# Graph attention layer inside a four-layer stack: order of work at the seam of its two passes

**Profile.** How to read it: one execution, slowest core, us unless ns; L and a number is a source line. 1 busy time by engine, 2 the same in 40 slices (tenths; PEclk the granted TensorE clock), 3 DMA queues, 4 the chain that set the end, 5 groups by cost and what they waited for, 6 DMA issues and landing times.

```text
span 888.5 us, 9830 instructions
## 1 busy us (share of the span) xinstructions
PE 831.5 (94%) x3966; PEld 495.8 (56%) x3966; DVE 598.8 (67%) x941; ACT 515.7 (58%) x402; POOL 35.2 (4%) x40
## 2 busy tenths in 40 slices
PE   7899977999997999999989999989999999989995
PEld 3232212322244433332468876768888888878884
DVE  3889877976745766757994325676688687854233
ACT  4999999999954899998647521011011101135530
POOL 0000000011200000000030000000000000000000
PEclk9899999999996999999999999999999999999999
DMA  6777755443332287866000000000000000000001
GB/s 228 276 285 283 288 225 183 174 166 143 134 154 92 108 296 285 289 249 240 1 1 1 0 1 1 1 0 1 1 1 0 1 1 1 1 0 1 24 24 47
DMA packets 17803, 93.42 MB, mean 105 GB/s; under 512 B 1888, under 2 KB 7008, under 8 KB 7136
## 3 DMA queue, kind: packets, MB, share of 16 engines
q1 hardware_dynamic: 17216, 92.68, 27.7%
q10 hardware_dynamic: 544, 0.13, 0.1%
HBM read 57.16 MB, written 35.65 MB: 104 GB/s over the span
## 4 chain that ended last, share of the span: by engine, by line
issue 51%; ACT 23%; PE 19%; DVE 5%; POOL 1%; DMA 0%; POOLq 0%; ACTq 0%; DVEq 0%
PE ps L1116 7%; ACT big L385 5%; PE ps L1121 4%; ACT big L392 3%; ACT x_now L407 3%; ACT x_now L413 3%; ACT x_now L385 2%; PE ps L1014 2%; PE ps L1095 2%; ACT f_all L407 1%; ACT big L407 1%; ACT big L413 1%; ACT f_all L413 1%; ACT x_now L392 1%; PE ps L1032 1%
## 5 line engine op out<-in xcount | busy, mean ns | idle before, releaser
L543 ACT ACTIVATE f_all<-f_all 128x1024 f32<-128x1024 f32 x32 | 33.8, 1057 | 209.3 <-DVE f_all L954 207.5
L1376 PE MATMUL ps<-node_a,f_all 128*128 128x257 f32 x512 | 115.3, 383 | 2.5 <-ACT f_all L543 2.5
L601 DVE TENSOR_TENSOR big<-big,adj_t 128x1024 f32<-128x1024 f32 x88 | 101.8, 1217 | 22.0 <-ACT big L392 22.0
L1349 PE MATMUL ps<-big 128*128 128x256 f32 x512 | 111.8, 379 | 0.0
L1376 PEld LDWEIGHTS ps<-node_a,f_all 128*128 128x128 f32 x512 | 97.4, 192 | 17.0 <-issue 2.7
L1349 PEld LDWEIGHTS ps<-big 128*128 128x128 f32 x512 | 96.7, 190 | 12.9
L1116 PE MATMUL ps<-big,node_b 128*64 128x512 f32 x352 | 88.3, 623 | 16.0 <-DVE big L601 16.0
L503 ACT ACTIVATE wide<-adj_t 128x1024 fp32r<-128x1024 bf16 x64 | 65.7, 1071 | 44.1 <-PE ps L1275 35.4
L385 ACT ACTIVATE big<-f_all,f_half 128x2048 f32<-128x2048 f32 x44 | 85.5, 1988 | 2.0 <-DVE f_all L749 1.9
L1156 PE MATMUL ps<-big,node_b 128*64 128x512 f32 x256 | 85.4, 595 | 0.8 <-DVE big L637 0.8
L392 ACT ACTIVATE big<-big 128x2048 f32<-128x2048 f32 x44 | 81.3, 1894 | 0.0
(11 more groups left out here) (198 smaller groups left out, 1176.5 us busy)
## 6 DMA issues: line engine op xcount, KB each, us to landing
big<-odd_heads SPq DMA_DIRECT2D x24, 1024.0 KB, 4.9
odd_heads<-big SPq DMA_DIRECT2D x22, 1024.0 KB, 3.9
node_a<-in_adjT SPq DMA_DIRECT2D x16, 1024.0 KB, 5.3
odd_heads<-x_now SPq DMA_DIRECT2D x10, 1024.0 KB, 4.5
f_all<-odd_heads SPq DMA_DIRECT2D x8, 1024.0 KB, 4.8
x_now<-in_x SPq DMA_DIRECT2D x1, 2048.0 KB, 9.6
out<-x_now SPq DMA_DIRECT2D x4, 512.0 KB, 2.9
w_all<-in_weights SPq DMA_DIRECT2D x1, 1792.0 KB, 9.3
```

The costliest lines, as they stand in the source:

```text
L601: v.tensor_tensor(tile[:, o:o + N // 2], tile[:, o:o + N // 2], adj_t[:, t % NB, o:o + N // 2], ALU.mult).then_inc(mask_done, 1)
L1349: mm = pe.matmul(ps[:, k % 4, b * ICH:(b + 1) * ICH], feat_1[:, f, (2 * k + b) * P:(2 * k + b + 1) * P], feat_2[:, f, n * ICH:(n + 1) * IC ...
L1376: mm = pe.matmul(ps[:, 4 + b, 0:F + 1], prob_t[:, n % 2, j, b * P:(b + 1) * P], vals[:, j, :], start=j == 0, stop=j == NB - 1)
```

**Old kernel.**

| what | value |
|---|---|
| time, median of 3 runs | 891.14 us (890.76 to 891.22) |
| time of the profiled execution | 890.35 us |
| its span | 888.5 us |
| TensorE matmul busy | 831.5 us (94%) |
| ScalarE busy | 515.7 us (58%) |
| VectorE busy | 598.8 us (67%) |
| mean granted TensorE clock | 0.979 |

**Task.**

```python
Xw = einsum("hnd,hde->hne", Xh, W)                 # 4 heads of 64
sig = sigmoid(f1[:, :, None] + f2[:, None, :])
att = masked_softmax(adj * sig, adj != 0)          # 4 x 2048 x 2048
Xc = (att @ Xw)                                    # first pass
Xn = batchnorm(Xc)
emb = batchnorm(elu(Xn @ Wm.T + bm) + Xn)          # "encode"
Y = att @ emb                                      # second pass, then W.T, elu, decode
x = layernorm(x + out)
...                                                # GCN layer, dense attention layer, GCN layer
# the dense attention layer needs Wq.T @ Wk and the products of its biases ("weight products")
```

**Patch.** The weight products move from step 29 of the first pass to behind the spreading of the second pair's reciprocals, and use PSUM banks 0 and 1. The second pair's sums are handed on in halves: TensorE signals after each half of the last step, and the copies, turns and inversions each work by half. TensorE's first encode product comes ahead of the bias shifts. ScalarE makes the tiles of steps 1 and 2 of the second pass earlier (tile 1 before the sums are copied, tile 2 before the copies of the weight products), and VectorE masks tile 1 ahead of the encode bias. The temporaries of the encode layer move to other memory. In the first step of the first pass ScalarE finishes the first head's tile before it starts the other's. Two of the loads of constants move from the SyncE queue to ScalarE's.

```diff
--- before.py
+++ after.py
@@ -146,7 +146,8 @@
         w_enc = wv0_s[:, :, :].rearrange("p a b -> p (a b)").rearrange("p (c f) -> p c f", c=FB)
         filled = [nc.alloc_sbuf_tensor_at(n + "_b", [P, N // 2], BF16, offset=base[n]) for n in ("v0_s", "wv0_s")]
         w_out = wbd_x[:, :, 0:P]
-        enc_e, enc_r = [att[:, 0, k * N // 2:(k + 1) * N // 2].rearrange("p (k n) -> p k n", k=2) for k in range(2)]
+        enc_tmp = [[node_b[:, (NB - 4 + 2 * k) * F:(NB - 2 + 2 * k) * F] for k in range(2)],
+                   [row_tmp[0], col_max[:, :, :].rearrange("p a b -> p (a b)")]]
         early_e, early_r = [att[:, 2, k * N // 2:(k + 1) * N // 2].rearrange("p (k n) -> p k n", k=2) for k in range(2)]
 
 
@@ -180,6 +181,7 @@
         feat_kept = sem("feat_kept")
         sums_kept = [sem("sums_kept0"), sem("sums_kept1")]
         sums_turned = sem("sums_turned")
+        last_sums = sem("last_sums")
         rinv_ready = sem("rinv_ready")
         xc_ready = sem("xc_ready")
         enc_scaled = sem("enc_scaled")
@@ -249,9 +251,13 @@
 
             return 7 - k % 2
 
+        def turned_bank(pair, g):
+
+            return 4 + g
+
         def row_bank(pair, i):
 
-            return (5, 6, 7, 4)[i] if pair else 4 + i % 2
+            return (6, 7, 4, 5)[i] if pair else 4 + i % 2
 
         WIDE = NB // 2
 
@@ -274,8 +280,6 @@
 
         @block.sync
         def _(sp):
-            sp.dma_start(wtbd_s[:], wtbd.rearrange("c p e -> p c e")).then_inc(in_h, 16)
-            sp.dma_start(v0_s[:], v0rep.rearrange("h p e -> p h e")).then_inc(in_h, 16)
             sp.dma_start(x_t[0], xT[0:P, :]).then_inc(in_x[0], 16)
             sp.wait_ge(in_x[0], 16)
             sp.dma_start(adj_row[:, 0, :], adjT[0:P, :]).then_inc(adj_in[0], 16)
@@ -295,7 +299,7 @@
                     sp.dma_start(row_s[:], rows).then_inc(in_w, 16)
             for k in range(SLOTS):
                 sp.wait_ge(spilled[k], 16 * SPILLS[k])
-            sp.wait_ge(att_done, STEPS)
+            sp.wait_ge(last_sums, 2)
             for u in range(STEPS):
                 if u == 3:
                     sp.wait_ge(full["emb"], 8)
@@ -357,6 +361,8 @@
 
         @block.scalar
         def _(act):
+            act.dma_start(v0_s[:], v0rep.rearrange("h p e -> p h e")).then_inc(in_h, 16)
+            act.dma_start(wtbd_s[:], wtbd.rearrange("c p e -> p c e")).then_inc(in_h, 16)
             act.dma_start(v1_s[:], v1.rearrange("c p e -> p c e")).then_inc(in_h, 16)
             act.dma_start(wbd_x[:, :, 0:P], wbd.rearrange("c p e -> p c e")).then_inc(in_h, 16)
 
@@ -398,7 +404,7 @@
                     act.wait_ge(att_done, STEPS - 2)
                     act.wait_ge(spilled[2], 16 * SPILLS[2])
                 elif u == 2:
-                    act.wait_ge(elu_done, 8)
+                    act.wait_ge(att_done, STEPS - 1)
                 elif u == 3:
                     act.wait_ge(full["emb"], 8)
                     act.wait_ge(var_ready, EMB_MEASURED)
@@ -439,8 +445,9 @@
                 if k >= 2:
                     act.wait_ge(elu_done, k - 1)
                 b = enc_bias[:, k % FB:k % FB + 1]
-                act.activation(enc_e[:, k % 2, :], ps[:, k, :], ACT.Exp, bias=b).then_inc(enc_e_ready, 1)
-                act.activation(enc_r[:, k % 2, :], ps[:, k, :], ACT.Relu, bias=b).then_inc(kept["enc"], 1)
+                e, r = enc_tmp[k % 2]
+                act.activation(e, ps[:, k, :], ACT.Exp, bias=b).then_inc(enc_e_ready, 1)
+                act.activation(r, ps[:, k, :], ACT.Relu, bias=b).then_inc(kept["enc"], 1)
 
             def keep_emb(ks):
 
@@ -452,32 +459,35 @@
             for i in range(NC):
                 act.wait_ge(full["f1"], i + 1)
                 act.activation(f1[:, 0, i * CH:(i + 1) * CH], ps[:, i, :], ACT.Copy).then_inc(kept["f1"], 1)
-            for t in range(STEPS):
+            for h2 in range(2):
+                tanh(0, h2)
+                exp(0, h2)
+            for t in range(1, STEPS):
                 for h2 in range(2):
                     tanh(t, h2)
                 for h2 in range(2):
                     exp(t, h2)
+            for u in range(2):
+                even_tanh(u)
+                even_exp(u)
+            act.wait_ge(sums_turned, 2)
+            for g in range(2):
+                act.wait_ge(last_sums, g + 1)
+                act.activation(row_tmp[g], ps[:, 6 + g, :], ACT.Copy).then_inc(sums_kept[1], 1)
+            keep_rinv()
+            even_tanh(2)
+            even_exp(2)
             act.wait_ge(full["m"], 1)
             for c in range(FB):
-                act.activation(w_all[:, W_Q, c, :], ps[:, 4 + c, 0:F], ACT.Copy).then_inc(kept["m"], 1)
-            act.activation(qk_add[:], ps[:, 5, F:F + 5], ACT.Copy).then_inc(kept["m"], 1)
-            even_tanh(0)
-            even_exp(0)
-            act.wait_ge(sums_turned, 1)
-            act.wait_ge(att_done, STEPS)
-            for g in range(2):
-                act.activation(row_tmp[g], ps[:, 6 + g, :], ACT.Copy).then_inc(sums_kept[1], 1)
-            keep_rinv()
-            even_tanh(1)
-            even_exp(1)
+                act.activation(w_all[:, W_Q, c, :], ps[:, c, 0:F], ACT.Copy).then_inc(kept["m"], 1)
+            act.activation(qk_add[:], ps[:, 1, F:F + 5], ACT.Copy).then_inc(kept["m"], 1)
             act.wait_ge(enc_bias_ready, 1)
             for k in range(7):
                 encode_parts(k)
             keep_emb((0, 1))
             encode_parts(7)
             keep_emb((2, 3, 4, 5))
-            even_tanh(2)
-            even_exp(2)
+            act.wait_ge(elu_done, 8)
             keep_emb((6, 7))
             even_tanh(3)
             even_exp(3)
@@ -607,15 +617,14 @@
                 for i in range(NC):
                     v.tensor_copy(xc[:, 0, i * CH:(i + 1) * CH], ps[:, i, :]).then_inc(feat_kept, 1)
 
-            def invert_sums(pair):
-
-                v.wait_ge(sums_turned, pair + 1)
-                turned = ps[:, 5 - pair, 0:32].rearrange("p (k q n h) -> p h k n q", k=2, q=BPC, n=2)
-                for h2 in range(2):
-                    ins = v.tensor_scalar(sums[:, h2, :].rearrange("p (k n q) -> p k n q", k=2, n=2), turned[:, h2],
-                                          TINY, None, ALU.max)
-                step(ins)
-                v.reciprocal(rinv[:, 2 * pair:2 * pair + 2, :], sums[:, :, :]).then_inc(rinv_ready, 1)
+            def invert_sums(pair, g):
+
+                half = slice(8 * g, 8 * g + 8)
+                v.wait_ge(sums_turned, 2 * pair + g + 1)
+                step(v.tensor_scalar(sums[:, :, half].rearrange("p h (n q) -> p h n q", n=2),
+                                     ps[:, turned_bank(pair, g), 0:16].rearrange("p (q n h) -> p h n q", q=BPC, n=2),
+                                     TINY, None, ALU.max))
+                v.reciprocal(rinv[:, 2 * pair:2 * pair + 2, half], sums[:, :, half]).then_inc(rinv_ready, 1)
 
             def keep_rinv(i):
 
@@ -686,10 +695,10 @@
                 for k in range(8):
                     i, c = divmod(k, FB)
                     cols = xc[:, c, i * CH:(i + 1) * CH]
-                    e = enc_e[:, k % 2, :]
+                    e, r = enc_tmp[k % 2]
                     v.wait_ge(enc_e_ready, k + 1)
                     v.wait_ge(kept["enc"], k + 1)
-                    v.scalar_tensor_tensor(e, e, 1.0, enc_r[:, k % 2, :], ALU.min, ALU.add).then_inc(enc_sum, 1)
+                    v.scalar_tensor_tensor(e, e, 1.0, r, ALU.min, ALU.add).then_inc(enc_sum, 1)
                     v.wait_ge(enc_sum, k + 1)
                     v.wait_ge(full["enc"], FB * (i + 1))
                     v.scalar_tensor_tensor(cols, cols, bn_a[:, c:c + 1], e, ALU.mult, ALU.add).then_inc(elu_done, 1)
@@ -763,7 +772,8 @@
                     for g in range(2):
                         v.tensor_copy(row_tmp[g], ps[:, 4 + g, :]).then_inc(sums_kept[0], 1)
                 elif t == NB + 1:
-                    invert_sums(0)
+                    for g in range(2):
+                        invert_sums(0, g)
                 elif t in (NB + 2, NB + 3):
                     for i in (2 * (t - NB - 2), 2 * (t - NB - 2) + 1):
                         keep_rinv(i)
@@ -778,7 +788,8 @@
                     take_degrees(g, ps[:, 4 + g % 2, :])
                     v.memset(pause[:], 0.0).then_inc(kept["deg"], 1)
             mask_even(0)
-            invert_sums(1)
+            for g in range(2):
+                invert_sums(1, g)
             v.wait_ge(in_w, 48)
             for i in range(NC):
                 normalise(1, i)
@@ -790,9 +801,9 @@
             step(bn_affine(power, G_ENC, B_ENC, bn_a, bn_b))
             for c in range(FB):
                 v.tensor_scalar(w_enc[:, c, :], w_all[:, W_ENC, c, :], bn_a[:, c:c + 1], None, ALU.mult).then_inc(enc_scaled, 1)
+            mask_even(1)
             v.wait_ge(shift_full, 1)
             v.tensor_tensor(enc_bias[:], par[:, BIAS_ENC, :], ps[:, 7, 0:FB], ALU.subtract).then_inc(enc_bias_ready, 1)
-            mask_even(1)
```

(38 more changed lines are left out.)

**Effect.** Change in run time: -0.5%.

Measured beside each other in 15 runs each, the changed kernel took 889.21 us (median, 885.63 to 892.29) and the kernel before 893.36 us (890.39 to 896.67). The ratio is 0.995 with an interval of 0.9933 to 0.9966: 0.5% faster, about 4.5 us, where 7.8 us had been forecast. Both kernels spread over some 6 us from execution to execution, and the kernel before had a median 2.2 us over the 891.14 us of its first three runs, so the ratio says more than the medians. The profiled execution took 885.74 us, its span is 884.0 us.

A forecast was written before the change was run, and what follows sets the result against it. A serial chain at the seam between the attention passes was taken as the bound, with ScalarE nearly always busy in the passes. Sums and halves 4.7, encode 3.0, head 0.6 made 8.3, less handoff losses 7.8 us: 883.3 us, range 880.0 to 887.0.

The forecast's parts named there:

- The sums sooner: Seam between the attention passes: without the weight products ahead of TensorE's last steps, the sums are copied 3.1 us sooner.
- Halves: Seam, from the start of the copies to the row spreading: two copies and half the turns, 1.6 us less than 3.88.
- Third early tile: Tiles remade early for the second pass: the third gives little, as ScalarE still waits for the turned embedding before the fourth.
- Encode layer: After the spreading: weight products fill TensorE's idle 5.14 us, clock 1.00, first product ahead of the shifts; about 3.0 us gained.
- Head: Kernel start: earlier first exponentials fill 1.89 us of ScalarE's idle time, later constants take 1.3 us back; net 0.6 us gained.
- its way to a slower kernel: Constants land behind x (3 us late), remade tiles delay sums and products, clock stays halved through spreading and encode; 893 us, chance 0.03.

**Why the prediction was right in direction and too high in size.**

The main cause of the measured outcome: the new order at the seam and the split of the first exponentials gain some 8 us, and the move of the two loads of constants gives back 3 to 4 of them. With these loads put back, the changed kernel took 0.9904 of the time of the kernel before (about 8.6 us less; interval 0.9871 to 0.9936); the loads moved alone made the kernel before 1.0037 times as long (about 3.3 us more; 1.0015 to 1.0059); all together it is 0.995, 4.5 us less. The first of these three rests on 4 runs (5.7 to 11.5 us). The traces say the same in smaller figures: the first decode step came 2.95 us sooner with the loads put back, and the stretches from the first score product to the first decode step are 8.1 us shorter than in the first trace of the kernel before and 6.7 us shorter than in a second one. What each part of the new order earns was not measured by taking it out alone, but for the weight products; the figures below are read from stretches of traces.

**The sums sooner (forecast 3.1 us): right in the rows, not seen in the time.** The prediction held that weight products of 4 us stood on TensorE's path to the last sums, and that ScalarE's second remade tile would then be what ends last. From ScalarE's last exponential to the copy of the sums it took 7.58 us instead of 10.77, 3.2 less, and no wait stands before the copy. With the products put back in the first pass, the second half of the sums was copied 4.3 us later, of which 1.6 us were products at a lowered clock in that execution. The timed runs show nothing of it: that kernel took 0.9952 of the time of the kernel before (0.9935 to 0.9968), the changed one 0.995.

**Halves (forecast 1.6 us): right.** Handing the sums on in two halves was to leave the two copies and half of the turns on the path. From copy to spreading 2.58 instead of 3.88 us, 1.3 less.

**Third early tile (forecast: little): right.** ScalarE idled 3.41 us for the turned embedding after it, and its fourth tile began at 302.55 us (304.73 before).

**Encode layer (forecast 3.0 us): the step that overrated the clock.** The prediction took the halved clock (0.50 from about 274 to 284 us before) for the work of TensorE's idle 5.14 us, and expected 1.00 once the weight products filled them. The clock did stay at 1.00 to 276, but then it stood at 0.50 to about 280 anyway (the first encode product took 3.65 us where 1.7 was forecast). ScalarE's first encode step came 5.34 us behind the scaled weights, where 3.6 was forecast and 6.00 measured before, and the stretch to the second pass was shorter by 1.84 us. With the remaining gap filled with products of zeros, the clock fell again in the one trace. Even the 1.84 us is not firm: in the kernel with 18 products of zeros at the head, which has the same seam, the clock was at 0.50 from 272 to 282 us, and the stretch took 23.93 us, longer than the 22.81 before; in the second trace of the kernel before it took 21.28. That the order of the products and the shifts gains something here is likely, as the first products start right behind the weights; how much on average, these traces do not settle. The prediction also passed over the spreading, which ran in part at 0.50 before and after: 5.38 us for its 64 products in both traces, and 3.71 in the two traces where the clock held 1.00 through it.

**Head (forecast a net gain of 0.6 us): the step that failed.** The prediction set 1.9 us gained by splitting the first exponentials against 1.3 us lost by the later constants. In the traces the head lost 5.93 us up to the first score product and won 1.64 behind it, a net loss of 4.3. The gain in it was right: the gap of 1.89 us before ScalarE's second tanh is gone, and the pass behind it is 1.64 us shorter. The loss was put at 1.3 us, and it has two parts. First, the constants release TensorE 2.8 us later: behind one another on ScalarE's queue, beside the 1 MB of x on the other, they need 5.2 to 5.8 us from issue to landing instead of 2.6 to 3.5. The prediction counted the later issue (1.0 us) and little for the sharing. It did name constants that land only behind x, 3 us late, as the first part of its way to a slower kernel, to which it gave 0.03; that part came true, as x had landed at about 5.8 us and the last constants at 7.5. The Trainium skill, "DMA: Bandwidth & Descriptors", "Queues, rings and completion order", has each DMA engine switch between the queues it has work for packet by packet; the trace agrees, as x, now on a queue by itself, landed in 5.1 instead of 6.1 us while the constants took longer. How much of their delay is the sharing, and how much that x is now issued 1.0 us sooner, was not taken apart. Second, and not in the sum at all: TensorE idles 3.18 instead of 0.42 us before the constants come, and the same products behind them took 7.12 instead of 3.95 us. With 18 instead of 6 products of zeros ahead, which cut that idling to 0.20 us, they took 3.94 us and the first score product came 2.9 us sooner. Since ScalarE has no idle time from the first tile to the last of the pass, all of it arrives at the seam: last exponential at 255.84 instead of 251.55.

**The slow products are not the change's alone.** With the loads put back, constants at 5.11 and 0.76 us of idling, they took 6.73 us in one execution; in two executions of the kernel before 3.95 and 4.05. So the kernel before may pay this in some executions as well, and the loads' own share of the time is the 3.3 us timed, not the 5.9 us of the two traces. The Trainium skill, "TensorE: Matmul & The Clock Gate", "What's actually happening", says that the point at which the clock rises varies from run to run of the same kernel, because the chip's observation of the activity doesn't start with the kernel; the traces agree (behind nearly the same idling, 3.18 to 3.28 us, the same products took 5.59, 6.16, 6.92 and 7.12 us in four executions).

**What the prediction left out by design: the unchanged part.** Of the 4.5 us between the two spans, 2.32 lie behind the first decode step, where nothing is changed. The first trace of the kernel before has stretches at half clock there (granted clock 0.89 in 455 to 470, 0.84 in 785 to 796), the changed one has 1.00. A second trace of the unchanged kernel has 1.00 as well and the same 472.93 us; four others of changed kernels lie at 472.9 to 476.6. So the same program shows both, and the change is not needed for it. Against that second trace (884.9 us) the changed kernel's (884.0) is only 0.9 us ahead: one pair of traces cannot carry a gain of 0.5% here, only the runs can.

**The clock in the timed runs.** Yet the clock may be part of what the change brings. The mean granted clock was 0.983 or more in 6 of the 15 timed runs of the changed kernel (885.6 to 886.0 us), and in 1 of the 27 runs of the kernel before timed beside the single changes (886.6 us); the others have 0.974 to 0.979. At this higher clock the two kernels differ by 1 us or less, so a good part of the 4.5 us goes with a clock that is down less often. The seam is one place for it: by the windows from 264 to 286 us the clock was down for about 7 us in the changed kernel's trace, and for about 14 and 10 us in the two traces of the kernel before. Whether that is all, or whether later falls are shifted as well, no run here tells.

**The number.** The change was forecast as 7.8 us and measured as about 4.5. The predicted time also hung on 891.14 us for the kernel before; beside the changed kernel it took 893.36. Both together put 889.21 us above the range of 880.0 to 887.0. The measured ratio on 891.14 us would give 886.7, just inside it: the gain was forecast too large because of the head, and the range was left with the help of the higher time of the kernel before.

**What to carry to other kernels.**

A load moved to another queue has to be priced by what it then shares the DMA engines with, and not only by its place in the order of issue: small constants beside a 1 MB load took about twice as long. When an engine that waits for them is one whose rate depends on what it did before, the wait has a second price: here 2.8 us of waiting brought 3.2 us of slow products, and twelve more products of zeros took these back. And when single executions differ by several us through the clock, compare stage by stage and look for gains in unchanged stages before adding anything up.

**What the runs showed of the hardware that was not expected.**

- The granted clock reads 1.00 in the first 16 us of the changed kernel's trace, and yet the 12 products of zeros took 4.70 us there against 2.75 before. In the trace of the kernel before with the two loads moved, the column does show 0.50 at 8 to 10 us behind the same idling. The Trainium skill, "TensorE: Matmul & The Clock Gate", "Seeing it yourself", warns that the clock's events in a trace have been seen to be unreliable; here the durations of equal products are the better clock.
- The clock fell to 0.50 in the encode stretch although TensorE was busy in all of the 2 us windows around it (with the gap filled: 0.77, 0.50 and 0.88 at 274 to 280 us; one trace).
- The same program took 472.93 and 475.25 us for the same unchanged stretch, and 886.58 to 896.21 us as a whole in seventeen runs. In sixteen of these the mean granted clock was 0.974 to 0.979, in the quickest 0.983.
